# Reordering the loads at the start of a two-layer block kernel on eight cores

## The chip, the cores and the metric

The kernel runs on all eight cores of one Trainium2 chip. Each core takes four of the 32 sequences; the weights are given to every core. The metric is the device time of the slowest core, in microseconds. Before the change it is 311.47 us in the median of three runs (311.46 to 313.36).

## What is computed

Two layers, each `x + attention(norm(x)) + ffn(norm(x))`, on 32 sequences of 256 tokens and 128 channels. Cut to what matters here:

```python
xn = layernorm(x)                                    # 32 x 256 x 128
# layer 0: windowed attention with 16 heads of 8, a latent (pooled) attention, a gate, and a ternary ffn
scores = einsum('bhnqd,bhnkd->bhnqk', q, k) * scale  # q, k, v = xn @ qkv_w + qkv_b
scores = where(allowed, scores, NEG); attn = softmax(scores)
# the ternary ffn normalises once more and clips by one maximum over ALL tokens of all sequences
xn2 = (xn - mean) * rsqrt(var + 1e-3) * gamma + beta
g = max(abs(xn2)); y = clip(xn2 * 128 / g, ...) @ w_q * (g * beta_w / 128)
# layer 1: attention by arccosh distances, and an ffn with two deep 512 x 512 matrices
h = silu(w1 x) * (w2 x); h = gelu(h1 h * h1_s); h = gelu(h2 h * h2_s); out = w3 h * w3_s
```

The maximum `g` is taken over all tokens, so every core loads all 32 sequences (in four chunks of 1 MB) beside its own four, and norms them only for this maximum.

## The kernel before

The program is written by hand, engine by engine: for each engine a list of calls sets the order of its instructions, and semaphores join them. There is no scheduler. An instruction that waits holds all that stands behind it on its engine. SP issues all transfers, on one queue.

SP (lines 380 to 504) begins with the packs `first` (latent weights) and `early` (identity, layer-0 projections), the core's own tokens in two transfers (`load_x`: sequence 0, then 1 to 3), the four chunks of all tokens, the ternary weights, the scales of the ffn, and the packs `rest` and `near` (layer-1 weights). Then comes the path of sequence 0: `write_parts(0, 0)` writes queries and keys, split in three bf16 parts each, to scratch in DRAM as soon as `parts_ready` is set; `unstack(0, 0)` reads them back restacked (`q_st`, `k_st`), waiting for those writes. `load_deep(1)`, the second deep matrix `h2t`, stands between the two. After them come `shift_ones` (two rows of ones into the keys), `first_bf` (the pack with the window masks) and `load_deep(0)`.

VectorE (from line 506) takes the moments of its own tokens (`moments0`), prepares value weights, norms sequence 0 (`normed(0)`, `xn`), takes the moments of chunk 0, prepares the latent gates from the pack `first`, and scales the normed tokens once more (`normed_again(0)`, `xf`). The moments of the other chunks, half chunks to norm, half maxima (`half_most`), the scaling of the weights (`layer1_weights`, line 615, of the pack `near`; `deep_weights(1)`, line 605, of `h2t`) and, right after that and one half maximum, the six window maxima of sequence 0 (`window_maxima`, line 693) follow. GpSimd makes the powers: `power0` and `power_again` for the own tokens, `chunk_scales(c)` for the chunks, and it splits queries and keys (`split(0, 0)`). ScalarE runs `transposes0(0)`, `half_normed(0)` (line 1424, which waits for the first `chunk_scales`), `operands0(0)` (queries and keys), `half_normed(1)` and so on. TensorE transposes sequence 0 once `xf` is there (line 2043), and its `window_scores(0, 0)` (line 1936) waits for the ones, the mask pack and all four restacking transfers.

Of the kernel before, what the change touches and what calls it, by code (L numbers as in the profile page):

```python
# [190 lines left out]
def bc(ap, shape):  # L191
    return ap.to_broadcast(list(shape))


def build(nc, A, out):
    ctx = ExitStack()
    with ctx:
# [11 lines left out]
        for pack, members in PACKS.items():  # L209
            packs[pack], at = sb(f"pack_{pack}", [P, sum(w for _, w in members)], BF16 if pack.endswith("_bf") else F32), 0  # L210
            for name, width in members:
                packed[name], at = packs[pack][:, at:at + width], at + width
# [93 lines left out]
        def use(name, s):  # L306
            b = holder[s, name]
            return Use(b, b.uses.index((s, name)))
# [72 lines left out]
        def _(sp):  # L381
            def load(pack):
                sp.dma_start(packs[pack][:], A[pack]).then_inc(pack_in[pack], 16)

            def load_ternary():

                sp.dma_start(scratch[:, 0:2 * D], A["ternary"]).then_inc(tern_in, 16)

            def load_scales():

                sp.dma_start(zc[:, KEEP:KEEP + 4 * HID], A["scales"]).then_inc(scales_in, 16)

            def load_deep(n):
                w = (h1t, h2t)[n]
                sp.dma_start(w[:], A[("h1t", "h2t")[n]].rearrange("(c p) n -> p c n", p=P)).then_inc(deep_in[n], 16)

            def load_x():

                sp.dma_start(x[:, 0], x_seq[:, 0]).then_inc(x_in[0], 16)
                sp.dma_start(x[:, 1:NB].rearrange("p b k d -> p (b k) d"), x_seq[:, 1:NB].rearrange("p b k d -> p (b k) d")).then_inc(x_in[1], 16)  # L400

            def load_chunk(c):
                sp.dma_start(px[c], x_chunk[c]).then_inc(pre_in[c], 16)

            def shift_ones():

                sp.wait_ge(k_cleared, 1)
                for e in range(2):
                    sp.dma_start(k_st[0][shift_row(e):shift_row(e) + 2, :, e, :], A["shift_ones"]).then_inc(ones_in, 16)

            def write_parts(layer, s):

                sp.wait_ge(parts_ready[layer][s], 1)

                q, k = (parts[layer][:, side] for side in range(2))
                for part, slots in enumerate((slice(0, 3), slice(3, 6), slice(6, 8))):
                    sp.dma_start(scr[s, layer, 0, :, slots, :], bc(q[:, part:part + 1, :], [P, slots.stop - slots.start, T])).then_inc(scr_written[layer][0].sem, 16)
                to = scr[s, layer, 1]
                sp.dma_start(to[:, 0:6, :].rearrange("p (a b) t -> p a (b t)", a=2),
                             bc(k.rearrange("p b t -> p (b t)").unsqueeze(1), [P, 2, 3 * T])).then_inc(scr_written[layer][1].sem, 16)  # L420
                sp.dma_start(to[:, 6:8, :], k[:, 0:2, :]).then_inc(scr_written[layer][1].sem, 16)

            def unstack(layer, s):


                if s and layer:
                    for n in range(UNITS1):
                        use(f"min{n}", s - 1).wait_full(sp)
                elif s:
                    use(f"exp{EXP_ORDER[-1]}", s - 1).wait_full(sp)  # L430
                elif layer == 0:
                    sp.wait_ge(k_cleared, 1)
                    sp.wait_ge(q_cleared, 1)
                if layer:
                    for side, stack in enumerate((q_st[1], k_st[1])):
                        sp.wait_ge(scr_written[1][side].sem, scr_written[1][side].at(s))
                        sp.dma_start(stack[:], scr[s, 1, side].rearrange("(p r) s t -> (r s) p t", p=HP)).then_inc(stacked[1].sem, 16)
                    return
                half = P // 2
                by_head = lambda side: scr[s, 0, side].rearrange("(p e d) s t -> e (d s) p t", e=2, d=HD)  # L440
                for side, stack in enumerate((q_st[0], k_st[0])):
                    sp.wait_ge(scr_written[0][side].sem, scr_written[0][side].at(s))
                    for e in range(2):
                        sp.dma_start(stack[e * half:(e + 1) * half, :, e, :], by_head(side)[e]).then_inc(stacked[0].sem, 16)
# [11 lines left out]
            def store(s):  # L456
                use("yffn", s).wait_drained(sp)
                sp.dma_start(out_seq[s], x[:, s]).then_inc(out_done.sem, 16)

            load("first")  # L460
            load("early")
            load_x()
            load_chunk(0)
            load_chunk(1)
            load_chunk(2)
            load_chunk(3)
            load_ternary()
            load_scales()
            load("rest")
            load("near")  # L470
            write_parts(0, 0)
            load_deep(1)
            unstack(0, 0)
            shift_ones()
            load("first_bf")
            load_deep(0)
            stack_maxima(0, 0)
            stack_maxima(0, 1)
# [28 lines left out]
        def _(dve):  # L507
# [21 lines left out]
            def normed(s):  # L529
                dve.wait_ge(rstd0, 1)  # L530
                if s > 1:
                    use("xT", s - 2).wait_full(dve)
                for k in range(BLK):
                    last = V.tensor_scalar(xn[:, s % 2, k, :], x[:, s, k, :], mean_of(st, s)[:, k:k + 1], rs[:, s, k:k + 1], ALU.subtract, ALU.mult)
                last.then_inc(xn_ready[s], 1)

            def normed_again(s):
                dve.wait_ge(rstd0b, 1)
                dve.wait_ge(xn_ready[s], 1)
                for k in range(BLK):  # L540
                    last = V.tensor_scalar(xf[:, s % 2, k, :], xn[:, s % 2, k, :], rs2[:, s, k:k + 1], None, ALU.mult)  # L541
                last.then_inc(xf_ready[s], 1)
# [17 lines left out]
            def latent_gates():  # L560
                dve.wait_ge(pack_in["first"], 16)
                gate_columns(w_rout[:, 0:D], LD, gate_r, w_rout[:, D:D + H])
                gate_columns(b_rout[:, 0:D], P, gate_r, b_rout[:, D:D + H])
# [6 lines left out]
            def chunk_moments(c):  # L570


                dve.wait_ge(pre_in[c], 16)
                pairs = slice(c * PRE // 2, (c + 1) * PRE // 2)
                for n in range(PRE // 2):
                    last = V.bn_stats(pst[:, c * PRE // 2 + n], px[c][:, 2 * n * D:2 * (n + 1) * D].rearrange("p (k d) -> p d k", k=2))
                own(last)
                tokens = pst[:, pairs].rearrange("p n (k c) -> p n k c", c=3)
                as_pairs = lambda a: a.rearrange("p (n k) -> p n k", k=2)
                V.tensor_scalar(as_pairs(pneg[c]), tokens[:, :, :, 1], -1.0, None, ALU.mult)  # L580
                V.tensor_scalar(as_pairs(pscale[c]), tokens[:, :, :, 2], (1.0 + FFN_LN_EPS) / D, LN_EPS * FFN_LN_EPS, ALU.mult, ALU.add).then_inc(pre_var, 1)
# [113 lines left out]
            def pool_tokens(s):  # L695
                use("xT", s).wait_drained(dve)
                if s:
                    use("rqkv", s - 1).wait_full(dve)
                own(V.tensor_reduce(out=pooled[:, 0, :], in_=xn_t[s % 2][:].rearrange("p (l c) -> p l c", c=POOL), axis=AX_X, op=ALU.add))
                V.tensor_copy(pooled[:, 1, :], pooled[:, 0, :]).then_inc(pooled_ready.sem, 1)  # L700
# [241 lines left out]
            moments0()  # L942
            value_weights()
            normed(0)
            chunk_moments(0)
            latent_gates()
            normed_again(0)
            chunk_moments(1)
            pool_tokens(0)
            chunk_moments(2)  # L950
# [1567 lines left out]
```

## Time and profile before

| | before |
|---|---|
| three timed runs, median (lowest to highest) | 311.47 (311.46 to 313.36) us |
| the profiled execution's own time | 309.85 us |
| its span on the slowest core (6); all cores | 308.1 us; 299.2 to 308.1 us |
| busy: TensorE, weight loads | 236.6 us (77%), 187.4 us (61%) |
| busy: VectorE, ScalarE, GpSimd | 229.5 us (74%), 213.2 us (69%), 140.1 us (45%) |
| moved by DMA, mean rate | 28.91 MB, 94 GB/s |

Times in the rows are microseconds from the start of the span. A row of the time order gives start, duration, engine, line, the operation with output and inputs, and in brackets how long the engine sat idle before it and what ended that. SPq is the queue on which SP issues transfers; a row of it is the issue, not the transfer. How long a transfer takes from issue to landing stands in the view of DMA issues.

### The profile page before, as it was taken

The numbers are of one execution on the slowest core, as the hardware profiler recorded it, in microseconds if no ns is written. First come the engines' busy times: TensorE is split into PE (matmuls) and PEld (weight loads), VectorE is DVE, ScalarE is ACT, GpSimd is POOL, SyncE is SP. The second block draws the span as 40 slices with busy tenths as digits, with TensorE's granted clock in tenths as the row PEclk, the third lists the DMA queues.
The fourth block names the chain that finished last, engine by engine and source line by source line (L and its number), as shares of the span: only waits on it lengthen the run. The fifth ranks groups of instructions, "written<-read, shape, count | busy, mean of one in ns | idle before, by whom it ended". The sixth has DMA issues, their size and how long they took to land.

```text
span 308.1 us, 7021 instructions; the slowest of 8 cores (299.2 to 308.1 us)
## 1 busy us (share of the span) xinstructions
PE 236.6 (77%) x2766; PEld 187.4 (61%) x2766; DVE 229.5 (74%) x467; ACT 213.2 (69%) x313; POOL 140.1 (45%) x179
## 2 busy tenths in 40 slices
PE   0026364786878999987879997999967778997994
PEld 0014342564545767865558886777957667886883
DVE  0689995867997398839979786999858988977021
ACT  0039894486232835169989986999999999979812
POOL 7397911938552765104895244946437200042000
PEclk9999586779995999999779997999995999999999
DMA  6997894046400290440500270440000270000000
GB/s 155 311 333 273 217 219 140 1 138 139 130 10 2 59 281 15 143 123 25 118 0 2 60 217 2 142 134 3 0 1 3 73 221 0 19 2 2 2 19 18
DMA packets 33157, 28.91 MB, mean 94 GB/s; under 512 B 1476, under 2 KB 30692, under 8 KB 32484
## 3 DMA queue, kind: packets, MB, share of 16 engines
q1 hardware_dynamic: 33124, 28.46, 32.7%
q8 instruction: 22, 0.36, 0.5%
q14 instruction: 11, 0.09, 0.1%
HBM read 19.48 MB, written 8.91 MB: 92 GB/s over the span
## 4 chain that ended last, share of the span: by engine, by line
PE 26%; DVE 11%; ACT 10%; issue 4%; POOL 1%; DVEq 0%; ACTq 0%
PE pav L2196 5%; PE pu L1975 3%; ACT zs L1600 2%; PE pu L2196 2%; ACT zc L1601 2%; DVE zmin L673 2%; DVE zs L901 2%; DVE zc L659 2%; PE pav L1975 1%; PE pu L1982 1%; PE pm L2217 1%; PE pm L2043 1%; DVE zs L896 1%; ACT zs L1643 1%; PE pav L2002 1%
## 5 line engine op out<-in xcount | busy, mean ns | idle before, releaser
L1975 PE MATMUL pu<-pack_early,zs 128*128 128x128 f32 x112 | 18.0, 286 | 9.2 <-DVE zc L659 4.9
L673 DVE TENSOR_REDUCE zmin<-zc 128x8 f32<-128x1024 f32 (+1 forms) x20 | 23.6, 1209 | 0.2
L2196 PE MATMUL pav<-hid,h2t 128*128 128x256 f32 x96 | 22.4, 381 | 0.0
L693 DVE TENSOR_REDUCE nmax<-pu 128x4 f32<-128x768 f32 (+1 forms) x18 | 18.5, 1053 | 5.1 <-PE pu L1891 5.1
L2002 PE MATMUL pu<-prob,v_st 128*32 128x64 f32 (+2 forms) x736 | 20.9, 269 | 0.8 <-ACTq L1658 0.8
L1600 ACT ACTIVATE zs<-zc 128x1024 f32<-128x1024 f32 x20 | 20.9, 1047 | 0.1
L1601 ACT ACTIVATE zc<-zc 128x1024 f32<-128x1024 f32 x20 | 20.8, 1042 | 0.0
L1643 ACT ACTIVATE zs<-zs 128x1024 f32<-128x1024 f32 x20 | 20.4, 1045 | 0.0
L1537 ACT ACTIVATE prob<-pu 128x1024 f32<-128x1024 f32 x17 | 17.1, 1029 | 4.3 <-PE pu L1959 4.2
L2002 PEld LDWEIGHTS pu<-prob,v_st 128*32 128x32 f32 x736 | 15.8, 111 | 6.1 <-issue 2.6
L1975 PEld LDWEIGHTS pu<-pack_early,zs 128*128 128x128 f32 x112 | 12.6, 147 | 11.1 <-issue 9.6
L2043 PE MATMUL pm<-pack_early,xn 128*128 128x128 f32 x16 | 4.2, 358 | 19.7 <-DVE xf L541 18.9
L2196 PEld LDWEIGHTS pav<-hid,h2t 128*128 128x128 f32 x96 | 17.7, 190 | 2.4 <-issue 0.2
L1324 POOL TENSOR_TENSOR zsr<-zsq,zsr 128x48 f32<-128x48 f32 x4 | 3.9, 964 | 31.2 <-ACT zsq L1601 31.2
L901 DVE TENSOR_TENSOR zs<-zc,zs 128x1024 f32<-128x1024 f32 x14 | 16.9, 1228 | 0.0
L1439 ACT ACTIVATE hid<-pu,pack_early 128x1024 f32<-128x1024 f32 x8 | 9.3, 1193 | 10.9 <-PE pu L2110 10.9
L1260 POOL TENSOR_SCALAR_AFFINE_SELECT prob<-prob 128x1024 f32<-128x1024 f32 x8 | 8.8, 1096 | 17.7 <-ACT prob L1537 17.7
L896 DVE TENSOR_TENSOR zs<-zs 128x1024 f32<-128x1024 f32 x12 | 14.5, 1227 | 2.0 <-ACT zs L1643 1.7
L1287 POOL TENSOR_TENSOR zs<-zc,zs 128x1024 f32<-128x1024 f32 x6 | 15.6, 2599 | 0.9 <-ACT zc L1601 0.9
L2196 PE MATMUL pav<-hid,h1t 128*128 128x256 f32 x64 | 15.7, 392 | 0.0
L2196 PE MATMUL pu<-hid,h1t 128*128 128x256 f32 x64 | 15.1, 384 | 0.6 <-DVE zc L659 0.6
L1449 ACT ACT_TABLE_LOAD x1 | 1.3, 1283 | 20.1 <-PE pm L2043 20.1
(304 smaller groups left out, 754.7 us busy)
## 6 DMA issues: line engine op xcount, KB each, us to landing
scr<-parts SPq DMA_DIRECT2D x16, 192.0 KB, 2.4
scr<-parts SPq DMA_DIRECT2D x8, 384.0 KB, 3.4
zc<-in_x_all SPq DMA_DIRECT2D x2, 1024.0 KB, 13.3
zs<-in_x_all SPq DMA_DIRECT2D x2, 1024.0 KB, 16.1
scr<-parts SPq DMA_DIRECT2D x16, 128.0 KB, 3.0
q_st<-scr SPq DMA_DIRECT2D x8, 256.0 KB, 4.4
k_st<-scr SPq DMA_DIRECT2D x8, 256.0 KB, 5.4
q_st<-scr SPq DMA_DIRECT2D x4, 512.0 KB, 4.1
```

Source lines behind the costliest of these rows:

```text
L673: V.tensor_reduce(out=dst, in_=src, axis=AX_X, op=ALU.min).then_inc(min_taken.sem, 1)
L693: V.tensor_reduce(out=dst, in_=src, axis=AX_X, op=ALU.max, negate=True).then_inc(u.free, 1)
L896: V.tensor_tensor(zs[:, c], zs[:, c], zs[:, c], ALU.mult).then_inc(sq_done[s][n], 1)
L901: V.tensor_tensor(zs[:, c], zc[:, c], zs[:, c], ALU.add).then_inc(sum_done[n], 1)
L1287: G.tensor_tensor(zs[:, c], zc[:, c], zs[:, c], ALU.add).then_inc(sum_done[n], 1)
L1537: S.activation(prob0[:, n * UNIT:(n + 1) * UNIT], u.ap, ACT.Exp, scale=SCALE).then_inc(u.free, 1)
L1600: S.activation(low, z, ACT.Sqrt, bias=(MIN_COSH - 1.0) / 2, scale=0.5)
L1601: return S.activation(high, z, ACT.Sqrt, bias=(MIN_COSH + 1.0) / 2, scale=0.5)
L1643: S.activation(zs[:, c], zs[:, c], ACT.Ln).then_inc(ln_done.sem, 1)
L1975: PE.matmul(u.ap[:, o + p * P:o + (p + 1) * P], zs[:, n * UNIT + o + p * P:n * UNIT + o + (p + 1) * P], ident[:], start=(p == 0), stop=Fal ...
L2002: return PE.matmul(u.ap[32 * g:32 * g + 32, v * BANK + queries.start:v * BANK + queries.stop], strip(k, h), src, start=first, stop=final)
L2196: last = PE.matmul(u.ap[:, c * T:(c + 1) * T], w[:, k, c * P:(c + 1) * P], src[:, k, :], start=(k == 0), stop=(k == HC - 1))
```

## The change

On SP the own tokens are loaded first, then the packs `early` and `first`; the mask pack and the two rows of ones follow the four chunks; and the second deep matrix is issued behind the restacking of sequence 0, next to the first. On VectorE the moments of chunk 0 move behind the latent gates and the second scaling. Nothing else is changed; no instruction is added or removed.

```diff
@@ SP: functions @@
+            def load_x0():
+
+                sp.dma_start(x[:, 0], x_seq[:, 0]).then_inc(x_in[0], 16)
+
             def load_x():
-
-                sp.dma_start(x[:, 0], x_seq[:, 0]).then_inc(x_in[0], 16)
                 sp.dma_start(x[:, 1:NB].rearrange("p b k d -> p (b k) d"), x_seq[:, 1:NB].rearrange("p b k d -> p (b k) d")).then_inc(x_in[1], 16)
@@ SP: order @@
+            load_x0()
+            load_x()
+            load("early")
             load("first")
-            load("early")
-            load_x()
             load_chunk(0)
             load_chunk(1)
             load_chunk(2)
             load_chunk(3)
+            load("first_bf")
+            shift_ones()
             load_ternary()
             load_scales()
             load("rest")
             load("near")
             write_parts(0, 0)
+            unstack(0, 0)
             load_deep(1)
-            unstack(0, 0)
-            shift_ones()
-            load("first_bf")
             load_deep(0)
@@ VectorE: order @@
             normed(0)
-            chunk_moments(0)
             latent_gates()
             normed_again(0)
+            chunk_moments(0)
             chunk_moments(1)
```

On SP, from the last writing of sequence 0's parts to the first maxima, before (`scr` is the scratch, `q_st0` and `k_st0` the restacked queries and keys, `h2t` and `h1t` the deep matrices, `m_t0` the maxima):

```order
L421 DMA scr<-parts0 128x512
L395 DMA h2t<-in_h2t 128x4x512
L444 DMA q_st0<-scr 64x8x256 [waits scr_written0q,q_cleared,k_cleared]
L444 DMA q_st0<-scr 64x8x256
L444 DMA k_st0<-scr 64x8x256 [waits scr_written0k]
L444 DMA k_st0<-scr 64x8x256
L409 DMA k_st0<-in_shift_ones 2x8x256 [waits k_cleared]
L409 DMA k_st0<-in_shift_ones 2x8x256
L383 DMA pack_first_bf<-in_first_bf 128x768
L395 DMA h1t<-in_h1t 128x4x512
```

The same place after the change:

```order
L423 DMA scr<-parts0 128x512
L446 DMA q_st0<-scr 64x8x256 [waits scr_written0q,q_cleared,k_cleared]
L446 DMA q_st0<-scr 64x8x256
L446 DMA k_st0<-scr 64x8x256 [waits scr_written0k]
L446 DMA k_st0<-scr 64x8x256
L395 DMA h2t<-in_h2t 128x4x512
L395 DMA h1t<-in_h1t 128x4x512
L456 DMA q_st0<-m_t0 1x8x256 [waits shift_hi0]
```

The matrix `h2t` has gone behind the four restacking transfers, and the ones and the mask pack have left this place for the start of the program.

On VectorE, from the scaling of the first statistics to the first pooling, before (`pst` the chunks' statistics, `w_gate` the latent gates' products, `zs` the chunk's means and variances, `xf` the tokens scaled again):

```order
L534 TENSOR_SCALAR xn<-x,st,rs 128x128 x2
L576 BN_STATS pst<-zc 128x6 x8
L580 TENSOR_SCALAR zs<-pst 128x16
L581 TENSOR_SCALAR zs<-pst 128x16
L546 TENSOR_TENSOR w_gate<-pack_first 32x128
L547 TENSOR_REDUCE pack_first<-w_gate 32x16
L546 TENSOR_TENSOR w_gate<-pack_first 128x128
L547 TENSOR_REDUCE pack_first<-w_gate 128x16
L541 TENSOR_SCALAR xf<-xn,rs2 128x128 x2
L576 BN_STATS pst<-zs 128x6 x8
```

The same place after the change:

```order
L537 TENSOR_SCALAR xn<-x,st,rs 128x128 x2
L549 TENSOR_TENSOR w_gate<-pack_first 32x128
L550 TENSOR_REDUCE pack_first<-w_gate 32x16
L549 TENSOR_TENSOR w_gate<-pack_first 128x128
L550 TENSOR_REDUCE pack_first<-w_gate 128x16
L544 TENSOR_SCALAR xf<-xn,rs2 128x128 x2
L579 BN_STATS pst<-zc 128x6 x8
L583 TENSOR_SCALAR zs<-pst 128x16
L584 TENSOR_SCALAR zs<-pst 128x16
L579 BN_STATS pst<-zs 128x6 x8
```

The statistics of chunk 0 and their two scalings have moved behind the gates and `xf`.

## Rows read from the trace of the kernel before

**Rows 1.** Waits, core 6, 40 to 60 us: total, times, longest

```profile
PE pu L1936 <- DMA pack_first_bf<-in_first_bf: 5.3, 1, 5.3
DVE nmax L693 <- PE pu L1891: 4.1, 2, 3.4
```

**Rows 2.** Cores: span and mean granted TensorE clock

```profile
core 3: 306.9 us, clock 0.956
...
core 5: 305.5 us, clock 0.950
core 6: 308.1 us, clock 0.922
```

**Rows 3.** Time order of VectorE, core 6: start, duration, what

```profile
10.18 1.09 DVE L523 BATCH_NORM_STATS2 st<-x 128x6 f32<-128x256 f32 x3 [1.16 <-DMA x<-in_x_own]
...
14.12 2.73 DVE L576 BATCH_NORM_STATS2 pst<-zc 128x6 f32<-128x256 f32 x8
...
18.32 0.48 DVE L541 TENSOR_SCALAR xf<-xn,rs 128x128 f32<-128x128 f32 x2
...
22.31 0.42 DVE L699 TENSOR_REDUCE pooled<-xn_t 128x64 f32<-128x256 f32 x1 [0.56 <-ACT xa_t L1450]
...
32.69 0.68 DVE L615 SCALAR_TENSOR_TENSOR pack_near<-pack_near,zc 128x512 f32<-128x512 f32 x1
...
44.39 2.27 DVE L605 TENSOR_TENSOR h2t<-h2t,zc 128x2048 f32<-128x2048 f32 x1
...
51.22 1.22 DVE L693 TENSOR_REDUCE nmax<-pu 128x8 f32<-128x1024 f32 x1 [3.43 <-PE pu L1891]
```

**Rows 4.** Time order of SP's issues, core 6, to 45 us

```profile
7.30 0.59 SPq L383 DMA_DIRECT2D pack_near<-in_near  x1
29.90 1.49 SPq L417 DMA_DIRECT2D scr<-parts  x3
...
32.50 0.71 SPq L395 DMA_DIRECT2D h2t<-in_h2t  x1
34.49 1.36 SPq L444 DMA_DIRECT2D q_st<-scr  x2
36.49 1.66 SPq L444 DMA_DIRECT2D k_st<-scr  x2
...
41.82 0.41 SPq L383 DMA_DIRECT2D pack_first_bf<-in_first_bf  x1
```

**Rows 5.** DMA issues, core 6, short stretches: count, KB each, us to landing

```profile
pack_first<-in_first SPq DMA_DIRECT2D x1, 632.0 KB, 6.4
...
pack_early<-in_early SPq DMA_DIRECT2D x1, 326.0 KB, 7.0
...
pack_near<-in_near SPq DMA_DIRECT2D x1, 832.5 KB, 23.6
...
h2t<-in_h2t SPq DMA_DIRECT2D x1, 1024.0 KB, 9.4
...
k_st<-scr SPq DMA_DIRECT2D x1, 256.0 KB, 12.5
```

**Rows 6.** Busy time by stretch, core 6; last: granted clock, DMA share, GB/s

```profile
8.00:16.00 8.00, 0.00 (x0) 0.00 (x0) 5.93 (x22) 0.00 (x0) 3.08 (x6) 1.00 1.00 313
```

**Rows 7.** Time order of GpSimd and of ScalarE, core 6

```profile
17.49 2.90 POOL L1196 TENSOR_TENSOR zs<-zs,mhalf 128x16 f32<-128x16 f32 x1
...
22.16 3.18 ACT L1424 ACTIVATE zc<-zc,zs 128x128 f32<-128x128 f32 x8
```

**Rows 8.** Restacking of sequence 1, core 6: its first issue; its last piece's landing

```profile
69.80 2.23 SPq L444 DMA_DIRECT2D q_st<-scr  x2
...
k_st<-scr SPq DMA_DIRECT2D x1, 256.0 KB, 4.9
```

**Rows 9.** Time order of VectorE, first window maximum, cores 3 and 5

```profile
49.92 1.22 DVE L693 TENSOR_REDUCE nmax<-pu 128x8 f32<-128x1024 f32 x1 [0.64 <-PE pu L1891]
...
47.46 2.09 DVE L693 TENSOR_REDUCE nmax<-pu 128x8 f32<-128x1024 f32 x2 [1.04 <-PE pu L1891]
```

## The prediction

> **What bounds the kernel now.** I read the waits between 40 and 60 us first, on core 6, the slowest. TensorE waits 5.3 us for the mask pack, and VectorE waits 4.1 us for TensorE's first window scores [rows 1]. The time order of VectorE shows what that costs: its earlier work is done at 47.79, and it starts the window maxima at 51.22, after 3.43 us idle [rows 2]. Most of what follows hangs on these maxima, so I expect a later or earlier start of them to move the end. The cores bear this out: the maxima start at 51.22, 49.92 and 47.46 on cores 6, 3 and 5 [rows 2, 3], and their spans are 308.1, 306.9 and 305.5 [rows 4]. The order is the same, and of the 3.8 us between cores 6 and 5, 2.6 are left at the end.
>
> Next I read when SP issues each transfer and how long each takes to land [rows 5, 6]. In this stage they land in the order of their issue. The second deep matrix is issued at 32.50 and lands 9.4 us later, at 41.9. The restacking of sequence 0 stands behind it: its last piece is issued near 37.1 and lands after 12.5, at 49.6. The mask pack, issued at 41.82, lands at 49.9. So the wait names the pack, but the restacked keys come only 0.3 us earlier, and moving the pack and the ones alone would give 0.3. What counts is the 1024 KB ahead of the restacking.
>
> At the start, VectorE gets the last of its own tokens at 10.18 [rows 2], behind two packs of 632 and 326 KB [rows 6]. Their scaled form (xf) is written only at 18.32, because the first chunk's moments (14.12, 2.73 us) stand before it [rows 2].
>
> **The change, part by part (core 6).**
>
> *Own tokens first.* The 958 KB of the two packs leave the tokens' way. At the 313 GB/s of the stretch from 8 to 16 us [rows 7] that is 3.1 us; I take 2.9, as the tokens then carry some of the start-up. Bounds: nothing, if that start-up is all (the 632 KB that came first took 6.4 us [rows 6]); 4.0, if the tokens, issued in the second microsecond, land as soon as a later piece of 256 KB does, after 4.9 [rows 8]. The packs land in the 2.9 us behind the tokens, and are wanted then; the bytes ahead of the four chunks are the same as before.
>
> The Trainium skill (DMA: Bandwidth & Descriptors, "Anatomy of one DMA") fits a transfer by 2.0 us plus its bytes over 436 GB/s. By that the 512 KB of tokens would land an estimated 3.2 us after issue and lead by some 5.7 us; the 632 KB pack took 6.4 here [rows 6] against 3.5 by the same fit, so I go by the rows.
>
> *Chunk 0's moments behind the scaled tokens.* xf leads by 3.7 us, more than the tokens, since it now waits for GpSimd's second power alone, which was done when GpSimd went on at 17.49 [rows 9]. But the moments of chunk 0 start at (18.32 - 3.7) + 0.5 = 15.1 instead of 14.12. GpSimd's power for their scale (2.90 us, from 17.49 [rows 9]) moves to 18.2 and ends, with the product, near 21.4. ScalarE's first normed half now waits for that; before, it waited for ScalarE's own transposes, until 22.16 [rows 9]. Its lead is 0.8, no longer 2.9, and so is that of the queries and keys behind it, and of their writing to scratch: 29.1 instead of 29.90 [rows 5]. VectorE leads by some 0.5 us at chunk 1, and the 0.56 it idled at the first pooling [rows 2] fall away, as the transposes come early: 1.05.
>
> *Mask pack and ones among the first loads.* 200 KB more stand before the near pack, 0.6 us at 313 GB/s. It landed at 7.30 + 23.6 = 30.9 [rows 5, 6], now at 31.5. VectorE wanted it at 32.69 [rows 2], now at 31.6. So it is hidden by 0.1 us only, and VectorE's lead on core 6 cannot pass 1.15, whatever the tokens gain. SP now meets the wait for the cleared keys early; the clearing is among GpSimd's first work and SP comes there after nine issues, so nothing is held. Without that cover, the chunks' other packs would be issued later, but they queue for 20 us anyway.
>
> *Deep matrix behind the restacking.* The restacking of sequence 1, with nothing before it, takes from its first issue at 69.80 to the landing of its last piece, issued near 72.7 and landing after 4.9: 7.8 us [rows 8]. From a first issue at 33.4 to 34.5 (34.49 before [rows 5], less 0.8, or, where the near pack still holds up the scratch writes, nothing) the restacked keys land at 41.2 to 42.3 instead of 49.6. TensorE was through with its earlier work at 49.9 - 5.3 = 44.6, now at about 43.6. So it no longer waits, and the first three score units are there before VectorE asks.
>
> *The deep matrix itself* is issued near 36.6 instead of 32.50, behind the restacking's packets, which end about a microsecond before they count as landed. Its 1024 KB are 3.3 us at 313 GB/s: it lands at 43.5 to 44.6. VectorE's scaling of it stands ahead of the window maxima; it came at 44.39 [rows 2], now at 43.3. **This is the new wait**: 0.2 to 1.3 us. I take 0.5, nearer the low end, as the scratch writes ahead no longer share their way with it. Bounds: nothing; 2.7, if it takes its old 9.4 us from 36.6; 5.8, if it takes the 12.5 of the slowest piece [rows 6]. Behind the waiting instruction stand a half's maximum and the six window maxima, and TensorE's fourth unit waits for those. The first deep matrix lands near 47, some five microseconds earlier than before; GpSimd's next split is not wanted until after the maxima.
>
> **Sum on core 6.** The maxima start at 47.79 - 1.05 + 0.5 = 47.2 instead of 51.22: 4.0 us. Score units ready in advance save 0.6 more of VectorE's waits inside the maxima (4.1 [rows 1] less 3.43). 308.1 - 4.6 = 303.5.
>
> **The other cores decide.** On core 3 VectorE waited only 0.64 for TensorE [rows 3]; it gains that and its lead. Core 3's maxima began 1.5 later than core 6's would have without the wait, so its near pack has more cover: its lead is between 1.05 and 2.2, I take 1.4, and it finds the matrix landed. 2.0 us: 306.9 - 2.0 = 304.9. Core 5, where the maxima waited 1.04 [rows 3], gains 1.04 + 1.05 - 0.5 = 1.6: 303.9. The slowest core is then at 304.9, **3.2 us less**. The profiled execution took 309.85 with a span of 308.1; against its own time the sum is 306.6. The median of the three timed runs is 311.47, 1.6 above it; 3.2 less is 308.3.
>
> **The rivals.**
>
> *The deep matrix's wait takes the place of the mask's (20%).* For it: transfers land in issue order, and the matrix now stands behind 1 MB in small pieces. Against it: the 9.4 us were the price beside scratch writes and restacking together. With 2.7 on core 6, arriving at 43.3, the matrix lands at 46.0; core 3, coming at 44.5, waits 1.5 and keeps 0.64 + 1.4 - 1.5 = 0.5, core 5 loses 0.6, core 6 keeps 1.8 + 0.6. The slowest core is at 306.4, 1.7 less: 309.8, and up to 311.4 where the lead is smaller too.
>
> *The tokens' lead carries through (11%).* If they lead by 4 us and the near pack lands by 30.5 in spite of its longer way, VectorE leads by 2 and more on all cores: core 3 at 303.5 or below, time 304.5 to 306.5. Against it stands the 0.1 us of cover at the near pack.
>
> *The moved moments eat the lead (6%).* With less than about 2.1 us gained by the tokens, the first normed half and the scratch writes come later than before. With nothing gained, VectorE is 1.85 later: core 3 loses 1.85 - 0.64 = 1.2 and core 6 gains 3.43 - 1.85 - 0.5 = 1.1, so the slowest is at 308.1 again: 310 to 312.
>
> *Slower: the deep matrix lands as late as the slowest piece did (5%).* The place is VectorE's scaling ahead of the maxima; 36.6 + 12.5 = 49.1. Core 3 then waits 4.6 and loses 4.6 - 2.04 = 2.6, ending at 309.5; core 6 loses 1.3 and ends at 309.4. That is 312.9, and 315 with less lead. It decides from 3.2 us of waiting on core 3 on (0.64 + 1.4, and the 1.2 by which it is not the slowest). Against it: that piece stood behind a full queue.
>
> **How the numbers follow.** The forecast, faster by 2 to 5 us (306.5 to 309.5), has the remaining 58%. Faster by over 1%, which is 3.1 us and about what a measurement here can tell from no change, needs 308.36 or less: three fifths of the forecast's case and all of the second rival, 46%. Slower by over 1% needs 314.6, the far end of the last: 3%. The rest, 51%, is within 1%. The range leaves out the better half of the second rival and the worse ends of the last two: 305.2 to 311.4.
>
> **What would show it.** Right: VectorE's last token statistics near 7.3 instead of 10.18; ScalarE's first normed half waiting for GpSimd, near 21.4; no wait of TensorE for a transfer at the first window scores; VectorE's scaling of the second deep matrix waiting under 1.5 us for its landing; maxima starting near 47 on all the slow cores. Wrong: maxima at 50 or later, behind the matrix; tokens that land after 8.5; or an earlier start that does not reach the end.

## The result and the profile after

The change makes the kernel slower: 315.12 us in the median (314.72 to 315.78, four runs) against 311.5 for the kernel before on the same chip, a ratio of 1.0104 with an interval of 1.0071 to 1.0138. The profiled execution took 314.72 us.

One slip in the prediction's text: its group numbers are not those of the section above it. Where the prediction writes rows 2, 3, 4, 5, 6, 7 and 9, it means groups 3, 9, 2, 4, 5, 6 and 7 there; 1 and 8 agree. Below, a group is named by its number in that section.

Cores after (span, mean granted clock); the slowest is now core 1, and all eight have become longer, by 2.7 us (core 2) to 13.5 us (core 0):

```profile
core 0: 312.7 us, clock 0.956
core 1: 313.0 us, clock 0.945
...
core 3: 312.6 us, clock 0.956
...
core 6: 311.2 us, clock 0.945
```

Core 6, from 40 to 60 us, who waited for whom (total, times, longest). These answer to [rows 1]:

```profile
POOL h1t L1318 <- DMA h1t<-in_h1t: 10.8, 1, 10.8
...
PE pu L1946 <- DVE nmax L696: 4.0, 1, 4.0
DVE h2t L608 <- DMA h2t<-in_h2t: 3.7, 1, 3.7
```

The mask pack is gone from the list, and TensorE waits for VectorE now, no longer the other way round. But VectorE waits 3.7 us for the second deep matrix. Its time order, which answers to [rows 3]:

```profile
6.45 1.09 DVE L526 BATCH_NORM_STATS2 st<-x 128x6 f32<-128x256 f32 x3 [2.12 <-DMA x<-in_x_own]
...
13.94 0.48 DVE L544 TENSOR_SCALAR xf<-xn,rs 128x128 f32<-128x128 f32 x2 [2.22 <-POOL rs L1215]
...
31.22 0.68 DVE L618 SCALAR_TENSOR_TENSOR pack_near<-pack_near,zc 128x512 f32<-128x512 f32 x1
...
46.64 2.29 DVE L608 TENSOR_TENSOR h2t<-h2t,zc 128x2048 f32<-128x2048 f32 x1 [3.65 <-DMA h2t<-in_h2t]
48.85 1.21 DVE L596 TENSOR_REDUCE zs<-hid 128x1 f32<-128x1024 f32 x1
49.98 3.89 DVE L696 TENSOR_REDUCE nmax<-pu 128x8 f32<-128x1024 f32 x4
```

VectorE is done with its earlier work at 46.64 - 3.65 = 42.99 and then sits still. SP's issues on that core, as in [rows 4], and two transfers' times from issue to landing, as in [rows 5]:

```profile
28.55 1.50 SPq L419 DMA_DIRECT2D scr<-parts  x3
...
32.80 1.36 SPq L446 DMA_DIRECT2D q_st<-scr  x2
34.21 1.31 SPq L446 DMA_DIRECT2D k_st<-scr  x2
35.56 0.62 SPq L395 DMA_DIRECT2D h2t<-in_h2t  x1
36.23 0.51 SPq L395 DMA_DIRECT2D h1t<-in_h1t  x1
```

```profile
h2t<-in_h2t SPq DMA_DIRECT2D x1, 1024.0 KB, 11.1
...
k_st<-scr SPq DMA_DIRECT2D x1, 256.0 KB, 8.7
```

The last piece of the restacked keys is issued at 34.88 and lands at 43.6; the matrix is issued at 35.56 and lands at 46.6. On core 1, the slowest, the chain of work that ended last goes right through it (start, duration):

```profile
29.00 4.62 DMA scr<-parts
...
36.42 12.32 DMA h2t<-in_h2t
48.74 0.02 issue
48.77 2.29 DVE h2t L608
51.06 1.13 DVE zs L596
52.19 2.00 DVE nmax L696 x2
```

| over the eight cores, us | before | after |
|---|---|---|
| own tokens, last landing | 8.7 to 11.4 | 4.9 to 7.5 |
| writing of the parts, first issue | 28.4 to 31.1 | 27.8 to 29.6 |
| restacked keys, last landing | 45.2 to 49.6 | 42.9 to 47.6 |
| second deep matrix landed | 39.7 to 43.3 | 46.1 to 50.3 |
| first maxima of sequence 0 (mean) | 46.6 to 51.2 (48.6) | 49.5 to 53.7 (51.7) |
| first maxima of sequence 3 (mean) | 147.7 to 155.0 (151.2) | 153.9 to 155.6 (155.1) |
| span (mean) | 299.2 to 308.1 (304.6) | 307.2 to 313.0 (310.5) |

In the changed kernel the first maxima start 5.8 to 6.6 us after the restacked keys have landed, on every core; before it was 1.2 to 2.1. So the keys no longer bind there, and VectorE's late scaling does.

In the mean the maxima of sequence 0 come 3.1 us later, those of sequence 3 come 3.9 later. The mean span grows by 5.9 us; the rest is lost between there and the issue of the first finished sequence's store (94.5 us before, 96.9 after, in the mean). Over all kernels and cores of this document that stretch took 92.1 to 100.1 us, in no order that follows the edits: it is long in e15, the fastest kernel below, and short in e14, which has the change's loads. So I count the 3.9 as the change's; with one profile of each kernel that is not shown. It is near the 3.6 by which the medians differ. The slowest cores alone do not show it: the maxima of sequence 3 stand at 155.0 us on core 6 before and at 155.3 on core 1 after, so of the 4.9 us between their spans 4.6 come later.

Of the kernels below, e3 and e8 were profiled in a disturbed execution, so nothing rests on their rows of the table alone.

### The profile page after: what moved, and what is told of

Same layout as the page of the kernel before. It is cut to its first block, busy times and chain, and to the rows that moved or that the text cites. A ratio compares the mean times of both kernels' runs of the same rounds, so it can differ in the third digit from the quotient of the medians.

```text
span 313.0 us, 7021 instructions; the slowest of 8 cores (307.2 to 313.0 us)
## 1 busy us (share of the span) xinstructions
PE 239.3 (76%) x2766; PEld 188.1 (60%) x2766; DVE 235.0 (75%) x467; ACT 213.5 (68%) x313; POOL 140.4 (45%) x179
## 3 DMA queue, kind: packets, MB, share of 16 engines
q1 hardware_dynamic: 33124, 28.46, 32.1%
## 4 chain that ended last, share of the span: by engine, by line
PE 36%; ACT 21%; DVE 20%; issue 8%; DMA 7%; POOL 5%; SPq 1%; DVEq 0%; ACTq 0%; POOLq 0%
PE pav L2199 6%; PE pu L2199 5%; DMA h2t<-in_h2t 4%; ACT zs L1603 4%; ACT zc L1604 4%; ACT prob L1540 3%; PE pu L1978 2%; DVE nmax L696 2%; ACT zs L1646 2%; PE pu L1962 2%; POOL zs L1199 2%; PE pm L2175 2%; DVE zs L904 2%; DMA x<-in_x_own 2%; DMA scr<-parts 1%
## 5 line engine op out<-in xcount | busy, mean ns | idle before, releaser
L1540 ACT ACTIVATE prob<-pu 128x1024 f32<-128x1024 f32 x17 | 17.0, 1026 | 4.9 <-PE pu L1962 4.8
L1978 PEld LDWEIGHTS pu<-pack_early,zs 128*128 128x128 f32 x112 | 12.6, 147 | 11.1 <-issue 9.6
L2199 PE MATMUL pu<-hid,h1t 128*128 128x256 f32 x64 | 15.9, 399 | 2.8 <-DVE zc L662 2.8
L1442 ACT ACTIVATE hid<-pu,pack_early 128x1024 f32<-128x1024 f32 x8 | 9.4, 1197 | 12.5 <-PE pu L2113 12.5
L2199 PEld LDWEIGHTS pu<-hid,h1t 128*128 128x128 f32 x64 | 12.3, 199 | 4.7 <-issue 2.9
L1658 ACT ACTIVATE prob<-pu 128x1024 f32<-128x1024 f32 x14 | 14.0, 1016 | 1.3 <-PE pu L1985 1.3
```

Of the source, the lines that this page charges most:

```text
L1540: S.activation(prob0[:, n * UNIT:(n + 1) * UNIT], u.ap, ACT.Exp, scale=SCALE).then_inc(u.free, 1)
L1978: PE.matmul(u.ap[:, o + p * P:o + (p + 1) * P], zs[:, n * UNIT + o + p * P:n * UNIT + o + (p + 1) * P], ident[:], start=(p == 0), stop=Fal ...
L2199: last = PE.matmul(u.ap[:, c * T:(c + 1) * T], w[:, k, c * P:(c + 1) * P], src[:, k, :], start=(k == 0), stop=(k == HC - 1))
```

## The experiments

The theory after the result (A): a large load that is queued right behind the restacking delays the restacking's own last piece and lands late itself; the move of `h2t` alone costs the time. The rival (B): the matrix or the restacking is slow for reasons of its own, or another part of the change costs the time. A further theory (D) arose on the way: GpSimd's wait for `h1t` heads a second chain to the same end. Each ratio is to the kernel before, run on the same chip; times are us, lowest to highest of the eight cores.

| kernel | restacked keys landed | first maxima, sequence 0 | `h1t` scaled from | first maxima, sequence 1 | ratio (95% interval) |
|---|---|---|---|---|---|
| before | 45.2 to 49.6 | 46.6 to 51.2 | 48.3 to 52.7 | 74.6 to 80.7 | 1 |
| after | 42.9 to 47.6 | 49.5 to 53.7 | 48.8 to 53.0 | 78.8 to 82.2 | 1.0104 (1.0071 to 1.0138) |
| e3 | 39.1 to 46.1 | 45.9 to 52.1 | 45.5 to 52.0 | 74.4 to 81.6 | 1.0073 (1.0034 to 1.0112) |
| e5 | 44.7 to 48.2 | 45.8 to 49.7 | 47.2 to 50.7 | 74.0 to 79.4 | 0.9993 (0.9959 to 1.0027) |
| e6 | 42.1 to 46.8 | 45.4 to 47.8 | 47.9 to 52.0 | 73.8 to 79.7 | 1.0030 (0.9990 to 1.0071) |
| e7 | 40.3 to 41.9 | 45.0 to 47.8 | 70.9 to 74.8 | 75.6 to 79.5 | 1.0134 (1.0050 to 1.0219) |
| e8 | 43.6 to 46.3 | 45.8 to 47.3 | 48.9 to 54.0 | 74.1 to 80.6 | 1.0059 (1.0012 to 1.0106) |
| e9 | 40.1 to 41.5 | 48.7 to 52.4 | 48.4 to 52.8 | 77.8 to 81.7 | 1.0103 (1.0046 to 1.0159) |
| e10 | 39.7 to 41.6 | 44.3 to 47.0 | 48.4 to 54.0 | 74.4 to 81.8 | 1.0048 (1.0008 to 1.0087) |
| e12 | 44.3 to 47.6 | 46.0 to 49.6 | 49.6 to 54.3 | 75.2 to 80.4 | 1.0043 (1.0001 to 1.0084) |
| e13 | 44.1 to 47.7 | 46.2 to 49.5 | 48.9 to 51.4 | 74.1 to 78.7 | 0.9994 (0.9957 to 1.0031) |
| e14 | 44.3 to 46.6 | 50.6 to 53.2 | 50.4 to 53.0 | 79.5 to 82.5 | 1.0063 (1.0027 to 1.0100) |
| e15 | 44.7 to 46.1 | 45.9 to 47.1 | 51.2 to 54.0 | 73.8 to 76.3 | 0.9926 (0.9885 to 0.9967) |
| e16 | 40.0 to 41.5 | 44.4 to 47.1 | 48.8 to 53.3 | 74.1 to 78.1 | 0.9975 (0.9951 to 1.0000) |
| e17 | 44.5 to 49.0 | 46.1 to 50.6 | 50.9 to 55.5 | 75.0 to 79.4 | 0.9985 (0.9945 to 1.0025) |
| e1 | 46.4 to 50.3 | 47.6 to 51.9 | 49.4 to 53.3 | 75.5 to 80.9 | 1.0022 (0.9986 to 1.0058) |

### Which part costs the time: e3 and e5

e3 makes only that move in the kernel before; e5 is the changed kernel with only that move undone.

```diff
 # e3, on before             # e5, on after
-load_deep(1)              | +load_deep(1)
 unstack(0, 0)             |  unstack(0, 0)
+load_deep(1)              | -load_deep(1)
```

> The kernel before, with the second deep matrix alone moved behind the restacking of sequence 0. Theory (the wait for the deep matrix ahead of the window maxima is what made the change slow): the matrix lands at 46 to 51, VectorE waits 2 to 6 us for it, the maxima start near 50 to 54 and the time is 312.5 to 316. Rival (the loss comes from the reordered start, not from the matrix): the maxima start where they did before or earlier, since the restacked keys land earlier; time 308 to 311.5.

> The changed kernel with the second deep matrix put back between the writing and the restacking of sequence 0; tokens first, masks and ones early, and chunk 0's moments stay as changed. Theory: VectorE's wait for the matrix is gone, the maxima again wait for the restacked keys, which land 0 to 1.5 us earlier than before; 308.5 to 311.5. Rival: the reordered start costs by itself, 313 to 316.

e3 is slower by 0.73%; e5 has the time of the kernel before. So the one move carries the loss, and all that is left of the change gives nothing that can be measured beside the old bounds. The restacked keys say why. In e5 their last piece lands at 46.1 us in the mean of the cores, with 1 MB ahead of it; in the changed kernel, where that 1 MB stands behind it, at 45.6. The three pieces before gain by the move (the last of the queries comes at 38.9 instead of 42.3 in the median), the last piece hardly does, and the matrix lands 8.7 us later (48.8 instead of 40.0, medians too).

### What is queued behind the restacking: e6, e7, e9

e6 moves VectorE's scaling of `h2t` behind the first maxima. e7 adds that both matrices are issued behind the first maxima's stacking and GpSimd's scaling behind `window(0, 3)`. e9 is the changed kernel with one more wait on SP.

```diff
 # e6, VectorE
-deep_weights(1)
 half_most(3)
...
+deep_weights(1)
 remote_bias(0)
 # e7, as e6, and on SP
-load_deep(1)
-load_deep(0)
 stack_maxima(0, 0)
 stack_maxima(0, 1)
+load_deep(1)
+load_deep(0)
 # e9, SP
 unstack(0, 0)
+sp.wait_ge(stacked[0].sem, stacked[0].at(0))
 load_deep(1)
 load_deep(0)
```

> The changed kernel with VectorE's scaling of the second deep matrix moved from ahead of the window maxima of sequence 0 to just ahead of the bias of the remote part, where VectorE idled 1.9 us; the transfers are as changed. Theory: the maxima start when TensorE has the restacked keys, near 46 to 49 instead of 49.5 to 53.7; 308.5 to 311.5. Rival (the matrix's wait only covers another one): the maxima start no earlier than 50; 313 to 316.

> As the run before, and both deep matrices are issued only behind the first maxima's stacking, GpSimd's scaling of the first one behind its last window of sequence 0. Nothing is queued behind the restacking any more. Theory A (the 2 MB queued behind the restacking slow its last piece): that piece lands by 42 instead of 43 to 47.6, the maxima start near 45 to 46, time 306 to 309. Theory B (the last piece is late by itself): it lands at 43 to 47 again, and the time is that of the run before.

> The changed kernel as it is, with one wait more on SP: both deep matrices are issued only once the restacked keys have landed. Theory A: the last piece lands at 40.3 to 42, the second deep matrix is issued some 6 us later than in the changed kernel and yet lands earlier, at 45 to 47 instead of 46.1 to 50.3, VectorE scales it at 45 to 47, the maxima start at 48 to 50 instead of 49.5 to 53.7, and the time is 310.5 to 313. Rival B (the matrix needs its 10 to 13 us from issue to landing whatever lies ahead of it): it lands at 52 to 55 and the time is 316 to 320.

e7 and e9 put nothing behind the restacking, and its last piece lands at 40.1 to 41.9 on all cores, against 42.9 to 47.6; the means of e9 and of the changed kernel are 40.8 and 45.6. That is A, with 2 MB behind. In e9 the matrix, on core 6, is issued 4.6 us later than in the changed kernel (40.12 instead of 35.56) and lands 0.9 earlier (45.7 instead of 46.6), in half the time. Issue to landing on that core, and VectorE's wait:

```profile
h2t<-in_h2t SPq DMA_DIRECT2D x1, 1024.0 KB, 5.6
h1t<-in_h1t SPq DMA_DIRECT2D x1, 1024.0 KB, 7.8
```

```profile
45.72 2.29 DVE L609 TENSOR_TENSOR h2t<-h2t,zc 128x2048 f32<-128x2048 f32 x1 [3.33 <-DMA h2t<-in_h2t]
```

e9's time is nevertheless that of the changed kernel, 1.0103: the matrix still comes after VectorE wants it. Earlier keys alone give nothing, because VectorE's order asks for `h2t` ahead of the maxima. With the scaling out of the way (e6) the maxima come at 45.4 to 47.8, earlier than in the kernel before. The kernel loses less than the changed one, but it is not faster than the kernel before (1.0030, 0.9990 to 1.0071). VectorE's scaling now stands further on; on core 1 of e6:

```profile
68.34 2.27 DVE L608 TENSOR_TENSOR h2t<-h2t,zc 128x2048 f32<-128x2048 f32 x1
```

and from the first to the second maxima it is 28.3 to 32.1 us in e6, 27.3 to 29.5 before. That these 2.27 us are what is paid there is not shown: the second maxima of e6 also come 25.9 to 27.7 us behind the start of GpSimd's scaling of `h1t`, which is the second chain described below. e7 loses again what it gained: in the mean its second maxima come 31.9 us behind the first (28.6 before) and its third 40.4 behind the second (38.1 before). GpSimd's 4.5 us of scaling now start at 70.9 to 74.8 us, ahead of the split of sequence 2; whether that causes the second of these delays was not tested. All three took longer than I had expected: e6 311.71 us (308.5 to 311.5), e7 315.08 (306 to 309) and e9 313.88 (310.5 to 313).

How the packets stand in the changed kernel on core 6 between 40.0 and 43.5 us, ahead of the landing of the last piece:

```profile
DMA packets 516, 0.97 MB, mean 276 GB/s; under 512 B 17, under 2 KB 54, under 8 KB 516
```

37 packets of 512 bytes (54 less the 17 smaller ones) are left in these 3.5 us, beside 462 of the matrices' 2 KB. So packets of the matrices are already moved while a little of the restacking is still to come. The Trainium skill (DMA: Bandwidth & Descriptors, "Why a DMA increments its semaphore by 16 and not by 1") says that the engines of one transfer finish independently and that it counts as landed only when all have; the row fits that, though it does not name the engine of a packet. Why the late few are later with a load behind them than without is not settled here.

### The second chain: e8, e10, e12, and e13 to e16 with GpSimd's order

e8 is e5 with `h1t` issued only after the restacked keys have landed, e12 the same wait in the kernel before, e10 is e9 with e6's later scaling. e13, e14, e15 and e16 are before, after, e8 and e10 with one change of GpSimd's order.

```diff
 # e8, e12, SP: ahead of load_deep(0)
+sp.wait_ge(stacked[0].sem, stacked[0].at(0))
 load_deep(0)
 # e13 to e16, GpSimd
-deep_weights(0)
 split(0, 1)
 normed_again(2)
+deep_weights(0)
```

> The changed kernel with the second deep matrix back between the write and the restacking, and with SP made to wait for the restacked keys and queries before it issues the first deep matrix (a wait of SP, no byte more or less). Theory A (a 1 MB load queued behind the restacking delays the restacking's last piece): the last piece of the keys lands at 42.5 to 44.5 us instead of 44.7 to 48.2, the first maxima start at 45.5 to 47, ScalarE's and GpSimd's later work keeps most of that, and the time is 307.0 to 309.5 us. Rival B (the last piece is late by itself, because of its 512-byte packets and the second deep matrix ahead of it): it lands at 44.7 to 48.2 as before and the time stays at 309.5 to 311. Rival C (the maxima come earlier but what follows them is bound elsewhere): maxima as under A, time 309.5 to 311.

> The run before this one in the list (both deep matrices wait on SP for the restacked keys) with VectorE's scaling of the second one moved behind the first maxima. Theory A with a cost of the scaling that is only moved: restacked keys at 40.3 to 42, first maxima at 44.5 to 47, the second sequence's maxima 28 to 31 us after the first's, time 308 to 311. Theory C (the scaling always costs its 2.3 us, later as well as here): second maxima at 75 to 78 as in the kernel before, time 310 to 313. If the delay by the queued bulk were not the cause, the keys land at 42 to 47 as in the changed kernel with the scaling moved.

> The kernel before with that wait on SP alone: the first deep matrix is issued once the restacked keys have landed. Theory A: the restacked keys land at 43 to 45.5 us instead of 45.2 to 49.6, the first maxima start at 46 to 48 instead of 46.6 to 51.2, time 308 to 310.5; beside the kernel with the tokens first it shows what the tokens' 1 us lead at the write is worth when no bulk is queued behind the restacking: up to 1 us. Rival B: nothing moves, time 310.5 to 311.5.

The keys bear A out only where both matrices wait. With 1 MB ahead of the restacking and none behind they land at 45.2 us in the mean in e8 and at 45.5 in e15 below, in e5, with 1 MB on either side, at 46.1. That is at most 0.9 us for the load behind, no more than what lies between the kernel before (47.0) and e13 below (46.3), which issue the same transfers in the same order; so with 1 MB behind a delay is not shown. The one ahead costs 4.4 and more over e9's 40.8. So the price is no fixed one per megabyte.

The first maxima start earlier than before in the mean (48.6), at 47.7 in e12, 46.8 in e8 and 45.7 in e10, and yet all three are slower than the kernel before, by 0.43 to 0.59%, though their intervals only just leave out 1. My expectations of the times of e8 and e12 were wrong, and e10's time came as its theory C had it, not as A. The table has the reason: the maxima of sequence 1 start 27.3 to 29.5 us behind those of sequence 0 in the kernel before, but up to 36.7 us behind them in e10, and over e10's cores 25.9 to 28.1 us behind the scaling of `h1t`. Core 6 of e10, GpSimd, ScalarE and VectorE:

```profile
53.96 4.52 POOL L1319 TENSOR_TENSOR h1t<-h1t,zc 128x2048 f32<-128x2048 f32 x1 [16.07 <-DMA h1t<-in_h1t]
...
61.48 1.19 POOL L1230 TENSOR_SCALAR xf<-xn,rs 128x128 f32<-128x128 f32 x2
```

```profile
63.95 0.38 ACT L1453 ACTIVATE xn_t<-pm 128x256 f32<-128x256 f32 x1 [6.76 <-PE pm L2047]
64.23 0.56 ACT L1454 ACTIVATE xa_t<-pm,pack_early 128x256 f32<-128x256 f32 x1
64.73 1.02 ACT L1541 ACTIVATE prob<-pav 128x1024 f32<-128x1024 f32 x1
```

```profile
81.82 1.22 DVE L697 TENSOR_REDUCE nmax<-pu 128x8 f32<-128x1024 f32 x1
```

GpSimd sits 16 us before the matrix, with the split of sequence 1 and the scaled tokens of sequence 2 (`xf`) queued behind it. ScalarE's copy of the transposed `xf` stands ahead of the exponentials of sequence 0 and waits 6.76 us for it. Theory D is read from such rows, and GpSimd's order tests it, with two calls moved together, so that it does not tell which of the two holds the chain:

> The kernel before with one change of GpSimd's order: the split of the second sequence's keys and queries and the third sequence's normed_again come ahead of the scaling of the first deep matrix instead of behind it. Over the runs so far the second sequence's maxima start 27 to 30 us behind the first's or 25 to 28 us behind the first deep matrix's scaling on GpSimd, whichever is later. Theory D (GpSimd's wait for the first deep matrix holds a second chain, through the third sequence's norms to ScalarE's exponentials, that ends with the first): here the scaling starts at 48 to 53 us as before, the split at 43 to 45 instead of 53 to 57, but the maxima themselves (46.6 to 51.2) still bind, so the second maxima come 27.5 to 29 us behind the first and the time is 309.5 to 311. Rival E (GpSimd's queue is the only chain): second maxima 3 to 4 us earlier, 306.5 to 308.5.

> The changed kernel with the same change of GpSimd's order. Theory D: the first maxima's chain alone binds there (28.5 to 29.3 us from the first to the second maxima), so nothing is gained: 313.5 to 315.5. Rival E: GpSimd's queue caused part of the loss, 310.5 to 312.5.

> The changed kernel with the second deep matrix between the write and the restacking, the first one issued once the restacked keys have landed, and GpSimd's split and norms ahead of its scaling. Without GpSimd's order the restacked keys landed at 43.6 to 46.3, the first maxima started at 45.8 to 47.3, but the second 27.7 to 33.3 us behind them, 25.2 to 26.8 us behind the late scaling. Theory D: with it the first maxima stay at 45.5 to 47.5, the second come 27.5 to 29 us behind them at 73.5 to 76.5, and the time is 307 to 309.5 us. If the second maxima stay at 76 to 80 the late scaling was not what held them, and the time is 310.5 to 313.

> The changed kernel with both deep matrices issued once the restacked keys have landed, VectorE's scaling of the second one behind the first maxima, and GpSimd's split and norms ahead of its scaling. Theory D: first maxima at 44.3 to 47, second ones 29 to 31 us behind them (28 as elsewhere and up to 2.3 for VectorE's scaling) at 74 to 77.5, time 307.5 to 310.5. If GpSimd's late scaling was not what held the second maxima in the run without this order (29.4 to 36.7 us behind), they stay there and the time is 311 to 313.

Core 0 of e16, with the first maxima at 45.39 (45.09 on e10's core 6) and `h1t` as late, 53.33:

```profile
43.20 1.16 POOL L1243 TENSOR_TENSOR qk_t<-qk_t,parts 128x512 f32<-128x512 f32 x1 [4.68 <-ACT parts L1461]
...
46.26 1.20 POOL L1230 TENSOR_SCALAR xf<-xn,rs 128x128 f32<-128x128 f32 x2
53.33 4.54 POOL L1319 TENSOR_TENSOR h1t<-h1t,zc 128x2048 f32<-128x2048 f32 x1 [5.87 <-DMA h1t<-in_h1t]
```

```profile
57.39 0.37 ACT L1453 ACTIVATE xn_t<-pm 128x256 f32<-128x256 f32 x1
57.66 0.56 ACT L1454 ACTIVATE xa_t<-pm,pack_early 128x256 f32<-128x256 f32 x1
58.11 1.03 ACT L1541 ACTIVATE prob<-pav 128x1024 f32<-128x1024 f32 x1
```

```profile
74.07 1.21 DVE L697 TENSOR_REDUCE nmax<-pu 128x8 f32<-128x1024 f32 x1
```

The exponentials begin 6.6 us earlier, the second maxima 7.8; over all cores the second maxima come at 75.7 us in the mean in e16 and at 78.0 in e10. So two chains meet at the second maxima, one from the first maxima (27 to 30 us) and one from `h1t` on GpSimd (25 to 28 us), and the later one counts. GpSimd's order alone gives nothing in the kernel before (e13), where the first chain binds as well, and it does not repair the changed kernel (e14, 1.0063). In e15 both chains are short, and e15 is the version that beats both kernels: 308.97 us against 311.14 on the same chip, a ratio of 0.9926 (0.9885 to 0.9967).

### What the other parts are worth: e17 and e1

e17 is the kernel before with e15's wait and GpSimd order, so e15 without the tokens first, the early mask pack and the later moments. e1 moves the tokens alone.

```diff
 # e1, SP
+load_x()
+load("early")
 load("first")
-load("early")
-load_x()
```

> The kernel before with the first deep matrix issued once the restacked keys have landed and GpSimd's split and norms ahead of its scaling: the faster version without the tokens first, the early mask pack and the later moments. If those parts are worth something once neither a queued load nor GpSimd binds, the restacked keys land 1 us later than the 44.7 to 46.1 of that version, at 44.3 to 47.6, the first maxima start at 46 to 49.6 instead of 45.9 to 47.1, and the time is 309.5 to 311. If they are worth nothing, the time is 308 to 309.5 as in that version.

> The kernel before with the own tokens' two loads ahead of the two weight packs and nothing else. The write of the parts comes 0.5 to 1.5 us earlier (28 to 29.5 instead of 28.4 to 31.1). If the lead carries through, the restacked keys land at 44.5 to 48.5 and the time is 309.5 to 310.5; if the bulk ahead of and behind the restacking eats it, they land at 45 to 49.5 as before and the time is 310.5 to 311.8.

e17 is 0.9985 where e15 is 0.9926, but on another chip, and the two intervals overlap; that the parts that gave nothing in e5 are needed in e15 is likely, not shown. e17 took 311.67 us, more than either of my expectations. In the profiles those parts keep the first maxima together: 45.9 to 47.1 over the cores with them, 46.1 to 50.6 without. The first maxima on e15's slowest core, 5, and on core 1 of e17:

```profile
46.40 1.23 DVE L697 TENSOR_REDUCE nmax<-pu 128x8 f32<-128x1024 f32 x1 [0.37 <-PE pu L1895]
```

```profile
50.63 2.09 DVE L694 TENSOR_REDUCE nmax<-pu 128x8 f32<-128x1024 f32 x2 [2.23 <-PE pu L1892]
```

e1 gives nothing by itself (1.0022): its tokens land at 6.3 to 7.6 instead of 8.7 to 11.4, but the parts are written at 28.9 to 30.1, later than the 28 to 29.5 that I had expected, and the restacked keys land at 46.4 to 50.3, as late as before (28.4 to 31.1 and 45.2 to 49.6). Neither the mask pack alone nor the moments alone was tried.

## Why the prediction was wrong

It forecast 308.3 us and a gain; the change loses 3.6. Step by step:

- **What bounds the kernel** held one way only. A later start of the maxima reached the end in the mean: 3.1 us at the first maxima are 3.9 at those of sequence 3. An earlier start did not: in e10 the first maxima come 2.9 us earlier in the mean and the kernel is 0.48% slower, held by the second chain that e16 shortens. That the cores' spans follow their first maxima was read from three cores; in the same trace core 1 starts them at 50.13 and core 4 at 49.09, with spans of 305.7 and 303.6, which breaks the order. After the change core 6's own maxima came 1.2 us earlier (49.98 after 51.22) while its span grew by 3.1.
- **Own tokens first** held: 2.9 taken, 10.18 - 6.45 = 3.7 measured on core 6, inside the bounds. The fit that the prediction quotes from the Trainium skill is stated in that section for transfers issued by GpSimd, and SP issues these; the lead of 5.7 us estimated by it did not come.
- **Chunk 0's moments** held in kind. ScalarE's first normed half now waits 2.84 us for GpSimd's power, which starts at 17.50 where I had 18.2; the lead is 1.4 at ScalarE and 29.90 - 28.55 = 1.35 at the write, 0.8 taken. The rows that answer to [rows 7]:

```profile
17.50 2.90 POOL L1199 TENSOR_TENSOR zs<-zs,mhalf 128x16 f32<-128x16 f32 x1 [3.66 <-DVE zs L584]
...
20.73 3.19 ACT L1427 ACTIVATE zc<-zc,zs 128x128 f32<-128x128 f32 x8 [2.84 <-POOL zs L1200]
```

- **Mask pack and ones** held: TensorE no longer waits for them, and the near pack's cover is as thin as forecast, nothing on core 6 and a wait of 1.3 us on core 1.
- **Deep matrix behind the restacking** failed first. It took the restacked keys' time from sequence 1's restacking, which has nothing before it; it also has nothing behind it. I had 41.2 to 42.3, and e9 shows that this was about right for a free queue (40.1 to 41.5); with 2 MB behind it was 42.9 to 47.6. It did not decide, since VectorE came later still.
- **The deep matrix itself** is the step that decided. Its landing at 43.5 to 44.6 assumed that it flows at 313 GB/s once the restacking is nearly through. It landed at 46.6 on core 6 and at 46.1 to 50.3 over the cores, so the term of 0.5 us, VectorE's wait for it, measured 3.65 on core 6 and 4.74 on core 1 (up to 6.43, on core 7). The 9.4 us of [rows 5] were put down to the scratch writes and the restacking beside it; behind both it took 11.1.
- **The other cores decide** failed with it: core 3, which was to find the matrix landed, had it at 49.1, and VectorE waited 5.28 us for it. That is the landing which the slower rival, given 5%, worked out as 36.6 + 12.5. Its loss of 2.6 us on core 3 came at the first maxima (52.42 after 49.92). That the measured 315.12 comes so near its time of 312.9 to 315 is partly luck: by it core 3 would have ended at 309.5, and it ended at 312.6. I called that row the price of a full queue and set it aside; the changed program fills the queue in the same way.
- **GpSimd's next split** "is not wanted until after the maxima" was wrong too, though it did not decide here: with its wait for `h1t` ahead of it (landed at 49.2 on core 6, 47 in the prediction) GpSimd heads a second chain, as e10 and e16 show.

## What to carry to other kernels

Moving a large load from ahead of a small, urgent transfer to right behind it on the same queue may free little, as it did here: look for the small transfer's last piece and for who waits for the large one, since here the one was hardly earlier and the other 8 us later. If the large load is wanted later, hold its issue until the small one has landed, and bring forward what is queued behind the engine that waits for it. Before an edit to one of two chains that meet, measure both, because the second one hides the gain of the first.

## What the runs showed that I had not expected

In these runs a subtraction or a masking of GpSimd that meets VectorE's scaling of `h2t` takes 1.7 to 2.6 us longer. On core 1 of e15 GpSimd's subtraction, 1.16 us elsewhere, takes 3.26 beside VectorE's scaling; on core 3 of e7 a masking takes 3.15, the next like it 0.63, beside a scaling that began at 65.85. It is so on all eight cores: the masking takes 3.15 to 3.19 us in e6, e7, e10 and e16, the subtraction 2.88 to 3.52 in e13, e15 and e17. So moving the scaling behind the first maxima put a wait into GpSimd's work too; what that costs the kernel was not tested.

```profile
43.18 2.27 DVE L609 TENSOR_TENSOR h2t<-h2t,zc 128x2048 f32<-128x2048 f32 x1
```

```profile
43.21 3.26 POOL L1243 TENSOR_TENSOR qk_t<-qk_t,parts 128x512 f32<-128x512 f32 x1 [5.31 <-ACT parts L1461]
```

```profile
65.47 3.15 POOL L1257 TENSOR_SCALAR_AFFINE_SELECT prob<-prob 128x512 f32<-128x512 f32 x1
68.58 0.63 POOL L1259 TENSOR_SCALAR_AFFINE_SELECT prob<-prob 128x512 f32<-128x512 f32 x1
```

VectorE's scaling itself keeps its 2.27 us. The Trainium skill (SBUF — State Buffer, "SBUF: two separate sides") says that a VectorE operation with two inputs in SBUF and a GpSimd operation that reads SBUF shut each other out for a whole instruction, the one that starts first winning. The first pair agrees; in the second GpSimd's recorded start lies 0.38 us ahead of VectorE's and it is GpSimd that loses, so there the measurement differs from the rule.
